# Edge attention: one tile with both halves of the keys, loaded a stage earlier; values stored in long rows; a second score product of 64 rows

## What was changed

Keys: eight loads in place of sixteen. One tile takes the hi half on partitions 0 to 63 and the lo half on partitions 64 to 127. The loads are issued by SyncE's queue in the stage that makes the values, once the copy of the keys to DRAM has landed. The first score product multiplies `[q_hi; q_hi]` with `[k_hi; k_lo]` in 128 rows, the second `q_lo` with `k_hi` in 64 rows; the product of the two lo halves is no longer made. Queries take three loads for a tile in place of two.

Values: the DRAM tensor is laid out by token instead of by head, and the tile in SBUF by head with the two halves of a head side by side. Four tiles of tokens are stored by one transfer in place of eight. The stage of the values no longer waits for its stores; SyncE waits for them at the start of the edge maximum stage, whose counts, mask, queries and scratch now lie where the values were.

```
 def product_stage(...)            # SyncE's program
             start_copies(k, sp, copies)
+            if reload:
+                end_copies(k, sp, copies)
+                for sem, dst, src in reload:
+                    sp.dma_start(dst, src).then_inc(sem, 16)
             if trip_store:
                 with sp.Fori(0, trips) as i:
                     sp.wait_ge(k.lo.sem, i * width + k.lo.count(RING + width))
                     for dst, src in trip_store(i):
                         sp.dma_start(dst, src).then_inc(k.aux2.sem, 16)
-                sp.wait_ge(k.aux2.sem, k.aux2.count(16 * stores))
-            end_copies(k, sp, copies)
+            if not reload:
+                if trip_store:
+                    sp.wait_ge(k.aux2.sem, k.aux2.count(16 * stores))
+                end_copies(k, sp, copies)

+def edge_keys(k):
+    return k.big[1][:, :].bitcast(BF16).rearrange("p (h n) -> p h n", h=HEADS)
+
+def key_loads(k, k_dram):
+    return [(k.atg[h // 2].sem, edge_keys(k)[a * DH:(a + 1) * DH, h:h + 2, :],
+             k_dram[a, h * DH:(h + 2) * DH, :].rearrange("(h d) n -> d h n", d=DH))
+            for h in range(0, HEADS, 2) for a in range(2)]

 def edge_max_stage(...)
-    keys = [k.big[2 + a][:, :].bitcast(BF16).rearrange("p (h n) -> p h n", h=HEADS) for a in range(2)]
-    w = k.big[1][:, :].bitcast(BF16)
+    keys = edge_keys(k)
+    w = k.big[3][:, :].bitcast(BF16)
...
-        @block.scalar
-        def _(act):
-            for h in range(0, HEADS, 2):
-                for a in range(2):
-                    for r in range(2):
-                        act.dma_start(keys[a][r * DH:(r + 1) * DH, h:h + 2, :],
-                                      k_dram[a, h * DH:(h + 2) * DH, :].rearrange("(h d) n -> d h n", d=DH)
-                                      ).then_inc(k.atg[h // 2].sem, 16)
...
+            sp.wait_ge(k.aux2.sem, k.aux2.count(0))
...
-                    for a in range(2):
-                        sp.dma_start(qa[a * DH:(a + 1) * DH, b, :, :],
-                                     q_dram[a, :, bass.ts(t, P)].rearrange("(h d) n -> d h n", d=DH)
+                    for a, dst in ((0, qa[0:DH, b, :, :]), (0, qa[DH:P, b, :, :]), (1, ql[0:DH, b, :, :])):
+                        sp.dma_start(dst, q_dram[a, :, bass.ts(t, P)].rearrange("(h d) n -> d h n", d=DH)
                                      ).then_inc(k.ring[2 + b].sem, 16)
...
-                            pairs = [(qa[:, b, h, :], keys[a][:, h, c * CH:(c + 1) * CH]) for a in range(2)]
+                            span = slice(c * CH, (c + 1) * CH)
+                            pairs = [(qa[:, b, h, :], keys[:, h, span]), (ql[0:DH, b, h, :], keys[0:DH, h, span])]

 def edge_attention_stage(...)     # the load of one head's values
-                sp.dma_start(vals[:, b, :, 0:2 * DH], v_dram[bass.ds(hp * 2 + b, 1), :, :, :]
-                             .rearrange("h p s d -> p (h s) d")).then_inc(s, 16)
+                sp.dma_start(vals[:, b, :, 0:2 * DH], v_dram[:, :, bass.ds(hp * 2 + b, 1), :]
+                             .rearrange("p s h d -> p (s h) d")).then_inc(s, 16)

 def layer1_graph(k)
-        v = k.TH(3)
+        v = k.big[3][:, :].bitcast(BF16).rearrange("p (t h n) -> p t h n", t=T, h=HEADS)
         def store_values(i):
-            return [(v_dram[:, :, bass.ds(i * RING + j, 1), (1 - a_) * DH:(2 - a_) * DH].rearrange("h p s d -> p h (s d)"),
-                     v[:, bass.ds(i * RING + j, 1), a_, :].rearrange("p s (h d) -> p (s h) d", h=HEADS))
-                    for j in range(RING) for a_ in range(2)]
+            return [(v_dram[:, bass.ts(i, RING), :, :].rearrange("p s h n -> p (s h n)"),
+                     v[:, bass.ts(i, RING), :, :].rearrange("p s h n -> p (s h n)"))]
+        def head_halves(i, j):
+            tile = v[:, bass.ds(tile_of(i, j), 1), :, :].rearrange("p s h n -> p (s h) n")
+            return tile[:, :, DH:2 * DH], tile[:, :, 0:DH]
...
-                     ("v_dram", [HEADS, P, T, 2 * DH], BF16), ("m_dram", [3, 8, N], BF16)):
+                     ("v_dram", [P, T, HEADS, 2 * DH], BF16), ("m_dram", [3, 8, N], BF16)):
```

More of the change, by code:

```diff
@@ L318, in product_stage @@
                   trips=LOOPS, turn=True, cols_out=D, pairs2=None, pre=None, copies=(), needs_copies=False,
-                  stats=None, trip_store=None, split=None, after=None, shaped=lambda y: y):
+                  stats=None, trip_store=None, split=None, after=None, shaped=lambda y: y, reload=()):
     assert not (after and (halves or pre or value_on == "scalar"))
@@ L2513, with edge_max_stage @@
 NEVER = -1e30
-def edge_max_stage(k, q_dram, k_dram, top):
+def edge_keys(k):
[4 more added lines that the diff above has]
+            for h in range(0, HEADS, 2) for a in range(2)]
+def edge_max_stage(k, q_dram, top):
     nc, ins = k.nc, k.ins
-    keys = [k.big[2 + a][:, :].bitcast(BF16).rearrange("p (h n) -> p h n", h=HEADS) for a in range(2)]
-    w = k.big[1][:, :].bitcast(BF16)
+    keys = edge_keys(k)
+    w = k.big[3][:, :].bitcast(BF16)
     counts = w[:, 0:2 * N].rearrange("p (b n) -> p b n", b=2)
     mask = w[:, 2 * N:4 * N].rearrange("p (b n) -> p b n", b=2)
-    qa = w[:, 4 * N:4 * N + 2 * HEADS * P].rearrange("p (b h n) -> p b h n", b=2, h=HEADS)
-    scratch = w[:, 5 * N:7 * N].rearrange("p (b n) -> p b n", b=2)
+    qa, ql = (w[:, c * N:c * N + 2 * HEADS * P].rearrange("p (b h n) -> p b h n", b=2, h=HEADS) for c in (4, 5))
+    scratch = w[:, 6 * N:8 * N].rearrange("p (b n) -> p b n", b=2)
     with nc.Block() as block:
-        @block.scalar
-        def _(act):
-            for h in range(0, HEADS, 2):
-                for a in range(2):
-                    for r in range(2):
-                        act.dma_start(keys[a][r * DH:(r + 1) * DH, h:h + 2, :],
-                                      k_dram[a, h * DH:(h + 2) * DH, :].rearrange("(h d) n -> d h n", d=DH)
-                                      ).then_inc(k.atg[h // 2].sem, 16)
         @block.sync
         def _(sp):
+            sp.wait_ge(k.aux2.sem, k.aux2.count(0))
             with sp.Fori(0, T // 2) as i:
@@ L2554, in _ @@
                 for b in range(2):
-                    pe.wait_ge(k.ring[2 + b].sem, i * 32 + k.ring[2 + b].count(16 + 32))
+                    pe.wait_ge(k.ring[2 + b].sem, i * 48 + k.ring[2 + b].count(16 + 48))
                     for h in range(HEADS):
                         if b == 0 and h % 2 == 0:
-                            pe.wait_ge(k.atg[h // 2].sem, k.atg[h // 2].count(64))
+                            pe.wait_ge(k.atg[h // 2].sem, k.atg[h // 2].count(32))
                         pe.wait_ge(k.valued.sem, i * (2 * HEADS) + k.valued.count(RING - 1 + b * HEADS + h))
                         for c in range(NC):
-                            pairs = [(qa[:, b, h, :], keys[a][:, h, c * CH:(c + 1) * CH]) for a in range(2)]
+                            span = slice(c * CH, (c + 1) * CH)
+                            pairs = [(qa[:, b, h, :], keys[:, h, span]), (ql[0:DH, b, h, :], keys[0:DH, h, span])]
                             last = accumulate(pe, k.bank[4 * (h % 2) + c], pairs)
@@ L2599, in edge_max_stage @@
         k.ring[b].base += 16 * (T // 2)
-        k.ring[2 + b].base += 32 * (T // 2)
+        k.ring[2 + b].base += 48 * (T // 2)
     for g in range(4):
-        k.atg[g].base += 64
+        k.atg[g].base += 32
 def edge_max_out_stage(k, top, m_dram):
@@ L2977, in layer1_graph @@
         wv = use_weight(k)
-        v = k.TH(3)
+        v = k.big[3][:, :].bitcast(BF16).rearrange("p (t h n) -> p t h n", t=T, h=HEADS)
         def store_values(i):
-            return [(v_dram[:, :, bass.ds(i * RING + j, 1), (1 - a_) * DH:(2 - a_) * DH].rearrange("h p s d -> p h (s d)"),
-                     v[:, bass.ds(i * RING + j, 1), a_, :].rearrange("p s (h d) -> p (s h) d", h=HEADS))
-                    for j in range(RING) for a_ in range(2)]
-        product_stage(k, lambda i, j: tokens_out(x, wv, tile_of(i, j)), as_is, t_halves(v), value_on="scalar",
-                      copies=[(k_dram.rearrange("h (b p) n -> p (h b) n", p=P), kf)], trip_store=store_values)
-        edge_max_stage(k, q_dram, k_dram, top)
+            return [(v_dram[:, bass.ts(i, RING), :, :].rearrange("p s h n -> p (s h n)"),
[3 more added lines that the diff above has]
+            return tile[:, :, DH:2 * DH], tile[:, :, 0:DH]
+        product_stage(k, lambda i, j: tokens_out(x, wv, tile_of(i, j)), as_is, head_halves, value_on="scalar",
+                      shaped=lambda y: y.rearrange("p (h d) -> p h d", h=HEADS),
+                      copies=[(k_dram.rearrange("h (b p) n -> p (h b) n", p=P), kf)], trip_store=store_values,
+                          reload=key_loads(k, k_dram))
+        edge_max_stage(k, q_dram, top)
         edge_max_out_stage(k, top, m_dram)
```

## The computation

```
for l in range(2):
    q = ((x @ Wq[l].T + bq[l]) * scaling).reshape(n, H, DH)
    k = (x @ Wk[l].T).reshape(n, H, DH)
    v = (x @ Wv[l].T).reshape(n, H, DH)
    scores = einsum('ehd,ehd->eh', q[tgt], k[srcidx])       # one score for each edge and head
    m = segment_max(scores, tgt, num_segments=n)            # the edge maximum
    p = exp(scores - m[tgt])
    s = segment_sum(p, tgt, num_segments=n)
    w = p / (s[tgt] + 1e-16)
    agg = segment_sum(w[:, :, None] * v[srcidx], tgt, num_segments=n)
    ...
```

## The kernel as it stood

| | |
|---|---|
| time, median of 3 runs | 6870.6 us (6864.56 to 6870.6) |
| profiled execution, its own time | 6880.31 us |
| span of the profile | 6878.5 us |
| busy: TensorE matmul, VectorE, ScalarE, GpSimd | 5325.8, 4112.3, 2062.9, 2022.1 us |
| mean granted TensorE clock | 0.897 of full speed |

### Its profile

The page is one execution under the profiler, slowest core; times in us unless marked ns, Lnnn a source line. Parts: engine busy times, 40 slices in busy tenths (PEclk is TensorE's granted clock), DMA queues, the critical chain, the costliest instruction groups (busy, mean ns, idle before and its releaser), DMA issues. The chain is left out here.

```text
span 6878.5 us, 112846 instructions
## 1 busy us (share of the span) xinstructions
PE 5325.8 (77%) x31743; PEld 2664.0 (39%) x32297; DVE 4112.3 (60%) x6558; ACT 2062.9 (30%) x3632; POOL 2022.1 (29%) x1588
## 2 busy tenths in 40 slices
PE   8978498977886768885686888476878876857898
PEld 3444143443342234442223444133334764423333
DVE  7854711245335978874497887765453666364565
ACT  1142111032120059962003997111322342210211
POOL 0012112100023359952334997200313420220110
PEclk9978699988998989998898999778979998878999
DMA  1030111011115134411512442013011001111000
GB/s 36 0 145 31 49 55 37 30 70 60 43 61 112 43 75 104 109 46 49 125 41 63 100 109 67 9 37 115 23 61 45 0 0 54 50 50 55 32 21 34
DMA packets 414980, 386.46 MB, mean 56 GB/s; under 512 B 247568, under 2 KB 312785, under 8 KB 414849
## 3 DMA queue, kind: packets, MB, share of 16 engines
q1 hardware_dynamic: 410240, 368.11, 18.5%
q10 hardware_dynamic: 4608, 16.78, 1.1%
HBM read 296.54 MB, written 79.89 MB: 55 GB/s over the span
## 5 line engine op out<-in xcount | busy, mean ns | idle before, releaser
L279 PE MATMUL banks<-weights,store 128*128 128x512 bf16 (+3 forms) x6962 | 1427.4, 359 | 223.0 <-PEq L333 65.4
L279 PE MATMUL banks<-store 128*128 128x512 bf16 (+3 forms) x5260 | 1044.1, 346 | 310.1 <-DVE moments L2579 111.5
L472 POOL TENSOR_TENSOR store<-tmp,store 128x512 f32 (+1 forms) x412 | 465.8, 1134 | 2504.8 <-ACT store L448 1739.4
L279 PE MATMUL banks<-store,weights 128*128 x4268 | 995.7, 391 | 183.3 <-PEq L2905 78.8
L279 PEld LDWEIGHTS banks<-weights,store 128*128 (+1 forms) x7080 | 692.7, 102 | 942.0 <-issue 327.7
L279 PEld LDWEIGHTS banks<-store 128*128 128x128 bf16 (+2 forms) x5344 | 442.7, 99 | 886.7 <-DVE moments L2579 239.4
L2806 ACT ACTIVATE banks<-banks 128x512 f32<-128x512 f32 x1024 | 596.3, 582 | 485.7 <-PE banks L2771 484.8
L279 PEld LDWEIGHTS banks<-store,weights 128*128 128x128 bf16 x4368 | 437.2, 100 | 742.0 <-issue 249.6
L2579 DVE CUSTOM_DVE_ANT_0 store<-banks,store 128x2048 bf16<-128x2048 f32 x256 | 575.0, 2289 | 104.5 <-PE banks L279 90.2
L2709 POOL TENSOR_TENSOR store<-store 128x512 bf16<-128x512 f32 x512 | 582.0, 1157 | 89.3 <-ACT store L2817 86.9
L2787 PE MATMUL banks<-store 128*128 128x129 bf16 x4096 | 501.5, 222 | 92.8 <-POOL store L2709 79.9
(11 more groups left out here) (358 smaller groups left out, 6472.5 us busy)
## 6 DMA issues: line engine op xcount, KB each, us to landing
store<-k_dram SPq DMA_DIRECT2D x192, 256.0 KB
store<-at_dram SPq DMA_DIRECT2D x80, 512.0 KB, 4.9
store<-xn_dram SPq DMA_DIRECT2D x9, 4096.0 KB
xn_dram<-tmp SPq DMA_DIRECT2D x128, 256.0 KB, 2.0
store<-v_dram SPq DMA_DIRECT2D x64, 512.0 KB
store<-a_dram SPq DMA_DIRECT2D x48, 512.0 KB, 4.7
store<-k_dram ACTq DMA_DIRECT2D x32, 512.0 KB, 19.7
store<-q_dram SPq DMA_DIRECT2D x192, 64.0 KB
```

The costliest lines, as they stand in the source:

```text
L279: last = pe.matmul(out, stationary, moving, start=start and n == 0, stop=stop and n == len(pairs) - 1, skip_group_check=True)
L472: pool.tensor_tensor(lo, shaped(k.tmp[0:rows_out, j, 0:cols_out]), hi, ALU.subtract).then_inc(k.lo.sem, 1)
```

## A guess before measuring

VectorE was taken to set the pace in the edge maximum stages except at their starts, bounded by store, counts and mask; some 24 us gained per stage, 48 us for both, gave 6822 us, range 6806 to 6846 us.

## Measured

Change in run time: +6.5%.

The changed kernel takes 7318.0 us (median of 4 runs, 7314.21 to 7319.78), the kernel before 6867.58 us beside it: a ratio of 1.0655 (95% interval 1.0637 to 1.0674), 450 us slower. The profiled execution took 7316.45 us; its mean granted TensorE clock is 0.835, where it was 0.897.

What follows compares the result with a forecast made beforehand.

Steps and rivals of the forecast that it cites:

- VectorE set the pace in the edge maximum stage: Edge maximum stages: VectorE's 256 maxima busy 575.0 us, idle 104.5 us ahead of them, 90.2 us of it ended by TensorE.
- the start gets shorter: Start of each edge maximum stage: first maximum near 2117 us instead of 2136.3 us; with later key waits some 24 us.
- The estimate of 5 us for the store: Start of the edge maximum stage: the last long value store takes an estimated 5 us to land, so 2103.5 us.
- The forecast's own terms, 2097.7 + 1 + 5: GpSimd's last half ready at 2097.7 us, about 1 us to issue the store and pass the block, 5 us to land.
- TensorE lacked the keys at the start: Edge maximum stage start: TensorE waits for keys, sixteen loads of 19.7 us each in a stage.
- the value loads of the attention would not change: Attention: value loads with rows of 2 KB stride, already in short packets, about 2100 for each load; no change expected.
- the 64-row product is hidden behind the maxima: Edge maximum stage: the second score product, in 64 rows, runs hidden behind VectorE's maxima; no duration given.
- The strongest way to the other side: Attention: scattered value loads outlast prefetch by 1.5 us in each of 64 heads, 96 us lost, about 6919 us; slower 0.05.

Runs made afterwards that it cites:

- the grouped one: Changed kernel with the same matmuls reordered: for each head the four 128-row products first, then the four 64-row ones; 7156.74 us.

## Review

### Why the prediction was wrong: the 64-row product was taken to be free

The prediction said 6822 us (6806 to 6846), faster; the time was 7318.0 us against 6867.6 us, slower by 450 us. The cause is the second score product with 64 rows: with it TensorE ran at the lower of its two clock levels through both edge maximum stages and lost time at every change between 128 and 64 rows. With that product alone put back to 128 rows, and all else as changed, the kernel took 6811.6 us. So the 64 rows cost 506 us, and the rest of the change gained 58.5 us.

Point by point:

- That VectorE set the pace in the edge maximum stage, but for its starts, was right of the kernel before: in the middle of the stage it was busy for 247 of 255 us, one maximum every 2.25 us, and TensorE had time to spare (203 of 255 us).
- That the start gets shorter was right. The first maximum was forecast near 2117 us in place of 2136.3 us, and came at 2112.5 us, because the last store and the counts landed sooner than taken: the counts were asked for at 2101.3 us (2103.5 forecast) and landed 3.6 us later (6.0 forecast). The estimate of 5 us for the store named no row; it landed 3.9 us after its issue. (The forecast's own terms, 2097.7 + 1 + 5, give 2103.7 and not 2103.5, which changes nothing.) With the second product in 128 rows VectorE's idle time ahead of the maxima fell from 104.5 to 48.3 us over both stages, and the time by 58.5 us, where 48 us were forecast.
- That TensorE lacked the keys at the start was not what the trace of before says of the first product: the wait of 37.52 us ahead of it was ended by the queries, which took 30.2 us to land beside the sixteen key loads. Only a later wait of 3.54 us was ended by keys. The step held all the same, since without the key loads in the stage the queries landed in 4.1 us.
- That the value loads of the attention would not change was right: 47314 packets against 46642 in stretches of 280 us, at the same 106 GB/s, and with the second product in 128 rows TensorE waits for these loads as long as before (28.9 us ahead of its 67-row products in both).
- The step that failed is the sentence that the 64-row product is hidden behind the maxima. It put the product's cost at nothing and gave no duration; it holds only if the eight matmuls of a maximum stay near the 1.9 us of before and below VectorE's 2.25 us. They took 4.32 us, and TensorE, not VectorE, set the pace for all but the first maximum of each stage. The trace of before had a product with fewer rows at full speed, one of 67 rows in the attention; but the step lies between 64 and 68 rows: with 68 rows in the second product the kernel took 6812.6 us. And it had a row that told of a cost. In a later stage, at 5540.9 us and a granted clock of 1.00, products of 10 rows and 65 columns stand among products of 128 rows and 65 columns: products of the same height start about 0.03 us apart, and the first one after a change of height 0.12 to 0.13 us after the last one ahead of it. Eight such changes of some 0.1 us on top of 1.9 us make 2.7 us for a maximum, an estimate from that row, and so a loss at the high clock already.
- The strongest way to the other side was looked for in the wrong place, in the attention's loads.

How 64 rows turn 1.9 us into 4.32 us has two parts, which the runs separate.

First, the clock. At the start of the stage TensorE had stood for 13.4 us, for 37.5 us in the kernel before, and began at 1.2 GHz in both. Products of 128 rows brought it to 2.4 GHz, and so did 128 and 68 rows in turn. With 64-row products in the stream, whether they alternated with 128 rows or stood alone, it stayed low: in the changed kernel the granted clock was 0.50 over a stage in which TensorE was busy for 548.6 of 551 us, and it stayed 0.50 when all products had 64 rows and no gap was between them (busy for 214 of 214 us; 7090.6 us). The Trainium skill, "TensorE: Matmul & The Clock Gate", Part 1, has it that activity of the engine releases the throttle, the lower clock; this trace agrees for streams of 128-row products, and shows 551 us of 128-row and 64-row products in turn that did not release it. The 64-row products do not pull a clock down that is up, however: with 128 rows in the first tile of each stage and 64 in the other 15 the clock stayed at 2.4 GHz for over 240 us and the kernel took 6895.8 us. Nor is being up once enough: with 32 extra products ahead of the stage the clock rose, TensorE then stood for 2.24 us, the clock fell and did not come back in that stage (7321.9 us). In the kernel before the clock fell too after a pause, of 3.54 us near the start of the stage (0.50 from 2152 to 2155 us), but its 128-row products had it back at 1.00 from 2156 us on.

Second, the change between 128 and 64 rows. Each adds about 110 ns: 540 instead of 427 ns from matmul to matmul at 1.2 GHz, 320 instead of 217 ns at 2.4 GHz (8 whole products in 1.90 us, the last 0.38 us long: 1.52 / 7). The Trainium skill, "TensorEngine Tiling (Array Packing)", Key Properties, states that a change of the tiling mode drains the engine, and the trace agrees with the 113 ns. (That 64 rows run in a divided array, and 68 or 128 in the whole, is the reading that fits this; no row shows the division itself.) With eight changes for a maximum this cost 227 us at the low clock (7318.0 us against the 7090.6 us of the form with 64 rows in all products, which has no change); with the four products of 128 rows ahead of the four of 64, two changes for a maximum, the kernel took 7156.7 us. At the high clock the eight changes make 2.61 us for a maximum, over VectorE's 2.25 us, and cost 84 us (with 128 rows in the first tile alone 6895.8 us, with 128 rows throughout 6811.6 us; 240 of the 256 maxima have the changes).

So of the 506 us some 90 (an estimate, 84 x 256 / 240) would be lost at the high clock too, and the other 416 or so hang on a clock that was low when the stage began and that its own products did not lift.

What stays open: why the clock does not rise with 64-row products was not seen, only that it does not. It can be the division of the array, or that less of the array is at work: each form that stayed low also gave it less work in the same time than 68 and 128 rows in turn did, the grouped one only by a little. Two products of 68 rows each would tell these apart; they were not run. And whether it was the pause of 2.24 us by itself that let the clock fall in the run with the extra products, or the pause together with the 64-row products around it, was not tried.

### What to carry to other kernels

A matmul with half the rows was not a cheaper matmul here: with the same 512 columns, 64 rows and 128 rows both came 0.43 us apart at 1.2 GHz. Mixed with 128 rows, 64 rows cost about 110 ns at each change, and the clock stayed at its lower level for whole stages that began low. Filling the rows (with a second copy, so that a term is added that was not needed) gave back 506 us, and so did passing just over 64 rows, to 68. When a change alters a matmul's shape, look in the trace for a row of that shape, or of one as small, beside the shapes around it (here the 10-row products, with 0.1 us at each change), and if there is none, price the engine's slower level, since "hidden behind another engine" holds only at the clock that was granted before.

### What was not expected of the hardware

- 68 rows ran at 2.4 GHz and 64 rows at 1.2 GHz, in otherwise equal stages (6812.6 against 7318.0 us).
- TensorE, busy for 99.6% of 551 us with 128-row and 64-row products in turn, was granted 0.50 of its clock the whole time; the same products, begun at 2.4 GHz, kept 1.00 for over 240 us.
- The gap at a change between 128 and 64 rows hardly depends on the clock: 113 ns at 1.2 GHz (540 - 427), 103 ns at 2.4 GHz (320 - 217).
